# Cross-attention scores in two bank pairs, one maximum for two heads, transposed scores in two banks

## What was changed

The score tile gets four banks, as two pairs of two heads; the transposed scores get two banks. VectorE takes the maxima of both heads of a pair by one `reduce_max` with a 2x512 input and two outputs, so it runs twice in a quad and not four times, and waits for both scores. The first score of a pair waits for the maxima of two pairs before. The wait counts of `maxed` are halved. `transposed_score` and `exponent` have no edited line, but their RING is now 2.

```diff
--- before.py
+++ after.py
@@ -756,7 +756,7 @@
 
     SCALE = float(XHD) ** -0.5
     PAIRS, QUADS, GROUPS, SLOTS = H // 2, 16, 4, 3
-    RING, ROWS = 3, 3 * XHD
+    RING, ROWS = 2, 3 * XHD
     FIRST_PIECE = 4
     WP = 2 * NP
 
@@ -819,7 +819,7 @@
         stats = sb("stats", [P, 2, 6], F32)
         scratch = nc.dram_tensor("ca_scratch", (2, 4, P, G), F16).ap()
         proj = pb("proj", [P, G], F32)
-        sc = pb("sc", [P, RING, G], F32)
+        sc = pb("sc", [P, RING, 2, G], F32)
         st = pb("st", [P, RING, G], F32)
         pv = pb("pv", [P, G], F32)
         loads, made, signed = sem("loads"), sem("made"), sem("signed")
@@ -929,10 +929,10 @@
                 m, pair, qt = 4 * (QUADS * c + qd) + k, 2 * (qd // 4) + k // 2, qd % 4
                 if qd == 0 and k == 0:
                     pe.wait_ge(stacked, 16 * 12 * (c + 1))
-                if m >= RING:
-                    pe.wait_ge(maxed, m - RING + 1)
+                if k % 2 == 0 and m // 2 >= RING:
+                    pe.wait_ge(maxed, m // 2 - RING + 1)
                 rows = slice(64 * (k % 2), 64 * (k % 2) + ROWS)
-                nc.tensor.matmul(sc[:, m % RING, :], qs[rows, c % SLOTS, pair, qt * P:(qt + 1) * P],
+                nc.tensor.matmul(sc[:, m // 2 % RING, k % 2, :], qs[rows, c % SLOTS, pair, qt * P:(qt + 1) * P],
                                  ks[rows, c % SLOTS, pair, :], start=True, stop=True).then_inc(score_done[k % 2], 1)
 
             def transposed_score(b, qd, k):
@@ -1009,14 +1009,15 @@
                 dve.wait_ge(rolled, 2 * (4 * e + u) + 2)
                 nc.vector.tensor_tensor(tf[:, u, :], tf[:, u, :], rf[:, u % 2, :], ALU.add).then_inc(rotated, 1)
 
-            def maximum(c, qd, k):
-                m, jj, a = 4 * (QUADS * c + qd) + k, k // 2, k % 2
-                dve.wait_ge(score_done[a], m // 2 + 1)
-                nc.vector.reduce_max(mx[:, qd // 4, qd % 4, 2 * a + jj:2 * a + jj + 1], sc[:, m % RING, :], AX.X
-                                     ).then_inc(maxed, 1)
+            def maximum(c, qd, jj):
+                n = 2 * (QUADS * c + qd) + jj
+                for a in range(2):
+                    dve.wait_ge(score_done[a], n + 1)
+                both = mx[:, qd // 4, qd % 4, :].rearrange("p (a j) -> p a j", a=2)[:, :, jj]
+                nc.vector.reduce_max(both, sc[:, n % RING, :, :], AX.X).then_inc(maxed, 1)
 
             def negate(g, c):
-                dve.wait_ge(maxed, 16 * (GROUPS * c + g + 1))
+                dve.wait_ge(maxed, 8 * (GROUPS * c + g + 1))
                 return link(nc.vector.tensor_scalar(nmf[:, g, :, :], mx[:, g, :, :], -1.0, M_CLAMP, ALU.mult, ALU.min))
 
             def clamp(g, c, negated):
@@ -1067,8 +1068,6 @@
                     weighed = qd % 4 == 0 and (attend if qd else ends)
                     grouped = qd % 4 == 0 and (maxima if qd else attend)
                     hq, of, to = (g, b, c) if qd else (3, b - 1, b)
-                    if maxima:
-                        maximum(c, qd, 0)
                     if weighed:
                         turn_weighed(hq, of)
                     if grouped:
@@ -1080,19 +1079,17 @@
                     if maxima and qd in (11, 12, 13, 15):
                         keep_values((11, 12, 13, 15).index(qd), c)
                     if maxima:
-                        maximum(c, qd, 1)
+                        maximum(c, qd, 0)
                     if grouped:
                         clamp(hq, to, negated)
                     if weighed:
                         inverted = invert(hq, of)
-                    if maxima:
-                        maximum(c, qd, 2)
                     if weighed:
                         divided = divide(hq, of, inverted)
                     if projects and qd in (3, 6, 9, 11):
                         add((3, 6, 9, 11).index(qd), e)
                     if maxima:
-                        maximum(c, qd, 3)
+                        maximum(c, qd, 1)
                     if weighed:
                         turn_back(hq, of, divided)
                     if pairs and qd == 11:
```

## What the kernel has to compute

```python
x = x + _L0_attn_ref(_layernorm(x), w_qkv, w_out)
x = x + _L0_xattn_ref(_layernorm(x), ctx, ctx, encoding, Wq, bq, Wk, bk, Wv, bv, Wm, bm)
x = x + _L0_ffn_ref(_layernorm(x), Wg, W1, W3, W2, Ws1, Ws3, Ws2)

def _L0_xattn_ref(query, key, value, encoding, ...):
    B, D, N, H = (4, 256, 512, 16)   # the eight batches of x come in as b = 8, d_model = 256, n = 512
    ...
    scores = jnp.einsum('bdhn,bdhm->bhnm', q, k) / np.float32(np.sqrt(HD))   # HD = 16
    prob = jax.nn.softmax(scores, axis=-1)
    x = jnp.einsum('bhnm,bdhm->bdhn', prob, v)
    out = jnp.einsum('oi,bin->bon', Wm, x.reshape(b, d_model, n)) + bm[None, :, None]
    return out
```

## The kernel as it stood

| what | us |
|---|---|
| three timed runs, median (lowest to highest) | 1810.97 (1808.18 to 1812.52) |
| profiled execution, its own time | 1800.39 |
| its span | 1798.6 |
| scores' maxima, first to last start | 473.7 to 999.3 |
| 600 to 1000 us: PE busy | 337.9 |
| the same: DVE busy | 345.8 |
| the same: ACT busy | 254.5 |
| the same: POOL busy | 121.4 |

### Profiler output for the unedited kernel

The page is one execution under the profiler, slowest core; times in us unless marked ns, Lnnn a source line. Parts: engine busy times, 40 slices in busy tenths (PEclk is TensorE's granted clock), DMA queues, the critical chain, the costliest instruction groups (busy, mean ns, idle before and its releaser), DMA issues. The chain is left out here.

```text
span 1798.6 us, 28538 instructions
## 1 busy us (share of the span) xinstructions
PE 1469.7 (82%) x9508; PEld 694.1 (39%) x9525; DVE 1069.6 (59%) x1833; ACT 621.4 (35%) x1105; POOL 682.7 (38%) x685
## 2 busy tenths in 40 slices
PE   2689999872478888888888859857999999999988
PEld 1245455440022222222222235424555555556443
DVE  7255565643577888888888654512544454444476
ACT  3223223131146566666666755101111111111121
POOL 6001010014463333332420123671765555667374
PEclk9799999985558999999999978988999999999999
DMA  5656264403381131131120012455666565663465
GB/s 187 188 164 187 72 198 115 156 2 91 70 245 30 42 70 31 42 60 42 30 59 1 1 51 100 166 208 161 168 163 173 146 173 140 180 184 90 128 200 181
DMA packets 197159, 211.25 MB, mean 117 GB/s; under 512 B 90000, under 2 KB 162256, under 8 KB 196688
## 3 DMA queue, kind: packets, MB, share of 16 engines
q1 hardware_dynamic: 167696, 123.67, 26.2%
q0 software_dynamic: 18592, 66.99, 12.0%
q10 hardware_dynamic: 10784, 19.47, 2.9%
HBM read 101.09 MB, written 88.87 MB: 106 GB/s over the span
## 5 line engine op out<-in xcount | busy, mean ns | idle before, releaser
L1015 DVE TENSOR_REDUCE ca_mx<-ca_sc 128x1 f32<-128x512 f32 x512 | 327.9, 678 | 88.8 <-PE ca_sc L935 88.2
L77 PE MATMUL re_ab<-fx_w,re_xt 128*128 x1800 | 295.0, 314 | 36.2 <-DMA re_xt<-slot_rows 36.1
L1155 ACT ACTIVATE ca_pt<-ca_st 128x512 f32<-128x512 f32 x512 | 264.6, 596 | 100.9 <-PE ca_st L947 100.9
L935 PE MATMUL ca_sc<-ca_ks,ca_qs 48*128 48x512 f16 x512 | 186.8, 416 | 53.6 <-DVE ca_mx L1015 31.7
L77 PEld LDWEIGHTS re_ab<-fx_w,re_xt 128*128 128x128 f16 x1800 | 173.2, 98 | 134.1 <-issue 39.3
L947 PE MATMUL ca_st<-ca_qs,ca_ks 49*128 49x512 f16 x512 | 172.5, 400 | 42.7 <-ACT ca_pt L1155 36.8
L77 PE MATMUL re_yp<-fx_w,re_ht 128*128 (+1 forms) x666 | 156.0, 379 | 0.0
L1725 POOL TENSOR_TENSOR fx_w<-re_raw_w,fx_w 128x272 f16<-128x272 f32 x224 | 153.7, 722 | 1.7
L960 PE MATMUL ca_pv<-ca_pt,ca_va 128*32 128x512 f32 x1024 | 148.6, 644 | 1.0 <-DVE ca_turned L1028 0.5
L680 POOL TENSOR_TENSOR sa_yt<-sa_yf,sa_yt 128x512 f16<-128x512 f32 x16 | 18.5, 1156 | 331.0 <-ACT sa_yt L628 331.0
L947 PEld LDWEIGHTS ca_st<-ca_qs,ca_ks 49*128 49x128 f16 x512 | 42.2, 95 | 238.1 <-ACT ca_pt L1155 150.2
(11 more groups left out here) (239 smaller groups left out, 2393.6 us busy)
## 6 DMA issues: line engine op xcount, KB each, us to landing
re_raw_w<-in_we POOLq DMA_DIRECT2D x56, 544.0 KB, 4.7
slot_rows<-sa_zeros SPq DMA_DIRECT2D x12, 1792.0 KB, 15.7
slot_outs<-re_ys ACTq DMA_DIRECT2D x74, 256.0 KB, 2.0
sa_scratch<-sa_qk SPq DMA_DIRECT2D x16, 512.0 KB, 4.0
ca_scratch<-ca_qk SPq DMA_DIRECT2D x64, 128.0 KB, 1.8
sa_qs<-sa_scratch SPq DMA_DIRECT2D x12, 512.0 KB, 6.6
sa_ks<-sa_scratch SPq DMA_DIRECT2D x12, 512.0 KB, 6.9
ca_qs<-ca_scratch SPq DMA_DIRECT2D x48, 128.0 KB, 3.9
```

Of the source, the lines that this page charges most:

```text
L77: last = nc.tensor.matmul(out, lhs(a, c), rhs(b, c), start=(c == 0 and n == 0), stop=(c == chunks - 1 and n == len(PRODUCTS) - 1))
L935: nc.tensor.matmul(sc[:, m % RING, :], qs[rows, c % SLOTS, pair, qt * P:(qt + 1) * P], ks[rows, c % SLOTS, pair, :], start=True, stop=True ...
L1015: nc.vector.reduce_max(mx[:, qd // 4, qd % 4, 2 * a + jj:2 * a + jj + 1], sc[:, m % RING, :], AX.X).then_inc(maxed, 1)
L1155: nc.scalar.activation(pt[:, (4 * qd + k) % 8, :], st[:, m % RING, :], ACT.Exp, scale=SCALE).then_inc(exp_done, 1)
```

## Expected

In cross-attention no engine alone was full: TensorE and VectorE, each about 85% busy, hinder each other, and TensorE also waits for ScalarE. About 47 us lost less 22 regained is +25: 1836 us, 8 in 10 between 1798 and 1864.

## Measured

The kernel now needs 0.79% more time.

| | before | after |
|---|---|---|
| median of the timed runs, us | 1810.97 (7 runs, 1806.4 to 1812.64) | 1824.03 (7 runs, 1819.69 to 1830.0) |
| ratio after / before (the two medians alone: 1.0072) | | 1.0079, 95% interval 1.0061 to 1.0097 |
| profiled execution, its own time and its span | 1800.39, 1798.6 | 1827.3, 1825.5 |

The account below looks back on a forecast made before the run.

Parts of the forecast that it names:

- The direction: Whole kernel: slower, 1836 us, at chance 0.69; faster by over 0.2% had 0.24, within 0.2% 0.07.
- Its sum: Cross-attention stage: about 47 us of cost less 22 us of waits for VectorE that go, +25 us.
- The cost of the lost bank: Transposed scores, two banks of three: 0.5 us later in two thirds of 128 quads, 43 us, about 47 with the end.
- VectorE's saving: Maxima in cross-attention: one over 1024 takes about 1.19 us in place of 1.35; 256 pairs save some 41 us.
- The step that failed: VectorE's maxima: 422 ns for 256 elements and 677 for 512 give a fixed part of about 165 ns.
- What it gives back: TensorE ahead of the scores: only its waits for VectorE return, 16.9 us in 600 to 1000, at most about 25.
- Where the loss would fall: Cross-attention: 0.5 us in two thirds of all 128 quads, plus a few us in the turn without scores.
- The strongest way to the other side: Cross-attention: VectorE's heavy quads set the pace, exponentials catch up, half of VectorE's saving reaches the end: about 1792 us.

## Looking back

### Why the prediction was right, and what it sized wrongly

**The main cause.** TensorE works in turns, one batch each. In all but the first and the last it computes scores, whose maxima VectorE takes, beside transposed scores, whose exponentials ScalarE takes; the last turn has transposed scores alone. The change takes a PSUM bank from the transposed scores, so TensorE waits for an exponential more often. In the turns that also have scores this is paid back in full by the paired maxima and the fourth score bank (525.6 us before, 523.1 after). In the last turn there are no scores and no maxima, nothing pays it back, and that turn is the measured loss. With three banks for the transposed scores again in that turn alone, the changed kernel took 1808.34 us, a ratio of 0.9992 (0.9967 to 1.0017) to the kernel before. The kernel before, made to wait as with two banks in that turn alone, took 1821.0 us, a ratio of 1.0081 (1.0053 to 1.0108). The full change has 1.0079.

**The direction was right, in part by luck.** The prediction was 1836 us (1798 to 1864), slower, because fewer banks for the transposed scores cost more than the shorter waits for VectorE give back; 1824.03 was measured. Where the two meet, in the turns with scores, it forecast a net loss and there was none. The loss came from the turn that the prediction had priced lower than it is. Its sum put 25 us on the whole, some 16 in the turns with scores and 9 in the last turn; the runs show about none and about 15 (1821.0 us for the last turn's waits alone). One error hid part of the other.

**The cost of the lost bank: right.** The prediction shifted each quad (four scores and four transposed scores) by 0.5 us, in two thirds of 128 quads, and came to 47 us with the last turn. With two banks for the transposed scores and nothing else changed, the kernel was slower by 2.39%, or 43 us. In the profile of that run the turns with scores took 564.3 us, 38.7 more than before, which over their 112 quads is 0.35 us each; two thirds of 0.5 is 0.33. In a quad of the full change at 708 us the first transposed score waited 0.30 us and the four took 0.24 us longer to start, 0.54 together. TensorE's idle time ahead of the transposed scores rose from 25.9 to 68.7 us in the 400 us from 600 on.

**VectorE's saving: half the size.** The prediction had the reduce of 1024 elements at about 1.19 us, a saving of 41 us over 256 pairs. The reduce took 1.214 us, but the saving is 20 us (busy time 327.9 against 307.6). The step that failed took the durations of single rows: before, reduces that ran back to back overlapped, so one cost 640 ns of VectorE (327.9 / 512) and not the 678 of its row. The whole-run groups of the two profiles show both numbers:

```profile
L1015 DVE TENSOR_REDUCE ca_mx<-ca_sc 128x1 f32<-128x512 f32 x512 | 327.9, 678 | 88.8 <-PE ca_sc L935 88.2
```
```profile
L1017 DVE TENSOR_REDUCE ca_mx<-ca_sc 128x2 f32<-128x1024 f32 x256 | 307.6, 1214 | 80.0 <-PE ca_sc L935 77.9
```

Of these 20 us little was left for VectorE as a whole, whose busy time in the turns with scores fell by 7.3 us (449.2 to 441.9). The division by the softmax denominators, which did not change, took 577 ns before and 848 after, 8.6 us in all; why, was not tried:

```profile
L1036 DVE TENSOR_TENSOR ca_quot<-ca_turned,ca_rden 128x256 f32<-128x256 f32 x32 | 18.5, 577 | 0.2
```
```profile
L1037 DVE TENSOR_TENSOR ca_quot<-ca_turned,ca_rden 128x256 f32<-128x256 f32 x32 | 27.1, 848 | 1.1
```

**What it gives back: sized too small, and looked for in one place only.** This is the term that the prediction missed by most. It allowed 22 us, the waits for VectorE that it saw ahead of the scores, "at most about 25" of them in the whole stage. There were 31.7 before and 20.7 after, so these waits gave 11 us. What came back in the turns with scores was 41.2 us by the profiles (564.3 with the two banks alone, 523.1 with the full change); by the timed runs of the whole kernel it was about 29 us (43 for the two banks alone less 14 for the full change, 0.79% of 1810.97), where the loss of the last turn counts too. Going from four single score banks to two pairs was worth about 18 us: with two banks for transposed scores and four single score banks the ratio was 1.0179, with pairs in the same banks 1.0079. The remaining 11 us are the fourth score bank, and less sure, as the intervals with three and with four single banks overlap.

The prediction looked at idle time alone, and more came back in TensorE's busy time. In the turns with scores TensorE was idle 25.5 us longer than before (114.6 against 89.2) and busy 28.0 us less (408.5 against 436.4), for nearly the same count of matmuls. Part of that is the granted clock, 0.91 before and 0.93 after over these turns; in the four stretches of 100 us from 600 on it was 0.97, 0.93, 0.97 and 0.98 before, and 1.00, 0.98, 0.98 and 1.00 after. TensorE also waited for VectorE ahead of its output product, 9.3 us in 400, and that fell to 1.9. How much of the gain is the clock's, and why the clock rose with the pairs, was not separated.

**Where the loss would fall: wrong.** The prediction spread its 43 us evenly over 128 quads, 16 of them in the last turn (5.4 us), and "a few" more there made 47: about 9 us for that turn. The last turn went from 41.7 to 62.5 us in the profile, and to 52.3 in the kernel before with the waits of two banks there. At the full clock a quad of it went from 2.47 to 2.87 us, by an estimate 15 x 0.40 = 6.0 us for the 15 quads of transposed scores that the turn issues. The rest of the 10.6 and 20.8 us stands beside a lower clock: the granted clock was 1.00 up to 1040 us before, and 0.83, 0.69 and then 0.50 in stretches of 20 us after. The same output product of 12 matmuls took 2.75 us at the full clock before and 5.30 us after:

```profile
1013.30 2.75 PE L77 MATMUL ca_proj<-ca_yt,ca_wm 128*128 128x512 f16 x12
```
```profile
1011.67 5.30 PE L77 MATMUL ca_proj<-ca_yt,ca_wm 128*128 128x512 f16 x12
```

The Trainium skill, "TensorE: Matmul & The Clock Gate", says in Part 1, "The HAM clock gate", that "the default state is throttled, and activity releases the throttle", and in "A second HAM failure mode: psum-queue depth-cycling" that short idle times of TensorE between groups of matmuls, while it goes round the PSUM banks, make the clock swing between its levels. For the last turn the traces agree: with two banks in the last turn the clock fell in all four profiles (its mean over that turn was 0.66, 0.81, 0.80 and 0.87), with three banks it stayed at 1.00 until 1040 us in both. For the turns with scores they do not: with the full change TensorE was idle longer there, and its clock was higher.

**The strongest way to the other side** was that VectorE's heavy quads set the pace and the exponentials catch up, with 1792 us. For the turns with scores it came half true, as their loss was cancelled; but even with the last turn mended the kernel came to no less than before.

### What to carry to other kernels

When a change moves a buffer from one ring to another, look for the stages in which only the ring that loses it is in use: what the other ring wins cannot pay there, and a shared average over the steady stage hides it. Where such a stage exists, the buffer of the idle ring is free to lend. Price an instruction that is merged away by the busy time divided by the count, and not by the mean duration of its rows, when the rows run back to back. And compare busy time as well as waits: here the gain was in TensorE's busy time, 28.0 us less, while its idle time grew by 25.5.

### What the runs showed of the hardware that was not expected

A wait of some tenths of a microsecond in each quad came with a lower clock, and the longer busy time was then more than the longer idle time. In the last turn, the waits of two banks put into the kernel before (0.40 us in a quad of 2.47) made TensorE idle 4.0 us longer (11.4 against 7.4), and busy 6.6 us longer for the same work; with the full change it was 3.5 and 17.3 us. The granted clock was 1.00 at first and left it during the turn: from 1040 to 1060 us it was 0.59 and 0.50. In both a transposed score waits for the exponential of two before, and yet the clock fell at different times, each seen in one profile; what decides when was not tried. In the turns with scores it went the other way: TensorE was idle 25.5 us longer, and its clock was higher than before (0.93 against 0.91). So the sum of idle time did not tell which kernel had the lower clock here; whether the length or the place of single waits does was not tried. The longest wait of a matmul for an exponential from 600 to 1000 us was 0.6 us in both.

A `TENSOR_REDUCE` with 128x1024 fp32 elements over two PSUM banks took 1214 ns, against 678 for 128x512 in one bank, and cost VectorE 1202 ns of busy time against 2 x 640.
